# A two-layer block with gathered weights, quantized layers and a long convolution: a new prefix

## The chip, the cores and the metric

One Trainium2 chip, the same program on 8 cores with different slices of the data. The time is the device time of the slowest core in microseconds. The cores don't talk to each other; they share the memory. Core `c` has row group `c // 2` (16 of 64 channels) and column group `c % 2` (512 of 1,024 output columns).

## The reference

```python
# x: (32, 64, 1024); cond, lengths: one integer for each of the 32 batches
W = weights[cond]                                  # (32, 64, 64), 16 sets
h = einsum('bct,bcd->bdt', x, W)
w = (unpack6(qweight0) - zero_point) * scale       # 6-bit codes, (1024, 1024)
x = x + einsum('bsk,nk->bsn', h, w) + bias0
# layer 1: a state-space kernel of length 1024 for each channel
K = 2 * real(sum_n Cs * exp(dt * A * arange(1024)))
u = x * (arange(1024) < length)                    # masked input
y = (causal_conv(u, K) + u * D) * (arange(1024) < length)
# any-precision weights: 4-bit codes through lut4, 8-bit codes through lut8
big = norm(y, axis=-1) > 64
x = x + where(big, y @ w8.T, y @ w4.T) + bias1
```

## The kernel before, in words

Each core runs five in-order instruction streams (TensorE, VectorE, ScalarE, GpSimd, and the SP queue for DMAs; ScalarE's stream also issues DMAs). The order of every stream is written out by hand, and semaphores tie them together. An instruction that waits holds back all that stands behind it in its stream.

Stages, in order of time:

- **Prefix.** `load_quad(j)` brings eight batches of `x`; `mix(j)` multiplies them with the block-diagonal weights `wbd` (16 matmuls); ScalarE's `rows_of_h(j)` copies the result to `h_sb` with its row sums; `turn(j)` transposes it on TensorE (8 transposes); `high_of_h(j)` (ScalarE) and `low_of_h(j)` (VectorE) split it in two parts in `ht`. There are four quads; 0 and 1 make up half h = 0 of the batches. The 6-bit codes arrive as `raw`, VectorE's `unpack` takes them apart, ScalarE's `convert` writes `q_t`.
- **Tiles.** `TILES` lists 16 pairs (h, k): 16 matmuls each give 128 columns of layer 0 for half of the batches. VectorE adds them to `x1t`, after ScalarE's `zero_points(n)` and GpSimd's `add(n)` have put the correction there; GpSimd masks them into `x1m`. Quads 2 and 3 are mixed and turned within the first tiles.
- **The kernel chain.** From the parameters VectorE, GpSimd (`waves`), VectorE (`whole_turns`), GpSimd (phases), ScalarE (`wave`, exponential and sine), GpSimd (`long_and_short`, ends with `e_ok`) make two factors; TensorE's `make_kernels` multiplies them, ScalarE copies, SP stores them to `kpad` and reads Toeplitz blocks (`strips`) back.
- **Convolution.** Four quarters (`conv0` to `conv3`): 96 matmuls, VectorE's `y_sb` with the row mask `mask_row`, 8 transposes, the split into `xc`.
- **Output.** Four blocks of 128 columns, two weight sets each, three products, then the choice by `mask8` and the store.

Beside all of these TensorE makes the layer-1 weights in 44 **units**. A chunk `c` has 8 (the first) or 12 groups and four units (t = 0, 2, 4, 6). A unit is 72 matmuls (48 in chunk 0) of a one-hot matrix `onehot` with a block-diagonal table `bd` into one of two PSUM buffers; VectorE picks the leaf (three predicated copies), ScalarE's `store` writes it to `w1` and frees the buffer. At t = 2 VectorE matches the low words of the next chunk (`matches`, needs `lo_words`), at t = 4 it spreads them into `onehot` (`spread`, needs `hi_words`). After a store at t = 6 ScalarE issues the loads of later chunks. `lo_words` comes partly from `four_dram`, an intermediate that the kernel itself writes to memory. GpSimd's `block_diag` makes `bd` from the lookup table split in three bf16 parts. `AFTER` says how many units stand behind each stage:

```python
AFTER = {"start": 2, "mix0": 2, "mix1": 3, "turned": 2}
AFTER |= {f"ffn{n}": 1 for n in range(NT)}
AFTER |= {f"conv{q}{h}": 1 if h == "a" else (1, 2, 1, 3)[q] for q in range(GROUPS) for h in "ab"}
AFTER |= {f"out{o}{l}{h}": 1 for o in range(2) for l in range(2) for h in "ab"}
```

So 9 units stand ahead of the tiles, 16 in them, 11 in the convolution, 8 in the output.

Of the kernel before, what the change touches and what calls it, by code (L numbers as in the profile page):

```python
# [11 lines left out]
P = 128  # L12
# [22 lines left out]
LO_W = LOW * FIRST * 32  # L35
# [14 lines left out]
def program(nc, ins, out):  # L50
# [8 lines left out]
    w_dram = nc.dram_tensor("w_dram", [B, C * D], F32).ap()  # L59

# [22 lines left out]
    const = packer(region(5), 5)  # L83
    ident = const("ident", [P, P], F32)
    ones = const("ones", [P, P], F32)
    mask_in = const("mask_in", [P, KT, B], F32)
    len_bc = const("len_bc", [P, B], I32)
    tid = const("tid", [P, KT], I32)
    len_row = const("len_row", [P, 1], I32)
# [3 lines left out]
    own_block = const("own_block", [P, GO], F32)  # L93
    own_bf = const("own_bf", [P, GO], BF16)
    bitsel = const("bitsel", [P, 1], I32)
    code_mask = const("code_mask", [P, LOW], I32)
    half_sel = const("half_sel", [P, 1], I32)
    chan0 = const("chan0", [P, 3 * KT], F32)
    nzs = const("nzs", [P, KT], F32)
    bias1 = const("bias1", [P, OT], F32)  # L100
    cond_sb = const("cond_sb", [B, 1], I32)
    hsum = const("hsum", [P, QUADS], F32)
    hsum_seen = const("hsum_seen", [P, 1], F32)
    d_skip = const("d_skip", [P, D // 4], F32)
    shift = const("shift", [P, 1], F32)
    step_no = const("step_no", [P, STEPS], F32)
# [11 lines left out]
    front = packer(r_q, 32)  # L118
    planes = front("planes", [P, 2, LOW - 1, P], I32)
    pairs = front("pairs", [P, 2, 4, P], I32)  # L120
    fours = front("fours", [P, FOURS, P], I32)
    r_h = region(32)
    raw = nc.alloc_sbuf_tensor_at("raw", [P, 4, 3, T // 2], I32, offset=r_h)
# [3 lines left out]
    codes = [nc.alloc_sbuf_tensor_at(f"codes{i}", [P, 4, T // 2], I32, offset=start)  # L127
             for i, start in enumerate((r_h + 24576, r_toep))]
# [11 lines left out]
    xin_w1 = w1[:].rearrange("p l k o -> p (l k) o")[:, :, P:P + T // 4]  # L140

    def x_in(j, i, half):

        if j % 2:
            return xin_w1[:, 4 * i + 2 * half:4 * i + 2 * half + 2, :]
        return xin[i][:, half * 512:(half + 1) * 512]
# [1140 lines left out]
```

## Time and profile before

| | |
|---|---|
| median of 3 runs | 285.22 us (281.87 to 299.21) |
| the profiled execution | 282.41 us, span of its slowest core 280.6 us |
| spans of the 8 cores | 267.4 to 280.6 us |
| granted TensorE clock, mean of each core | 0.907 to 0.962 of full |
| DMA | 32.95 MB, mean 117 GB/s |

Times count from the first instruction of the core, all rows are of core 0, the slowest. "Busy" is the time in which an engine executes; "x" counts instructions. The last three columns of a window are the granted TensorE clock, the busy share of the 16 DMA engines and the GB/s moved. In the rows L768 is a unit's matmuls, L843 a tile's, L794 a mix, L805 a turn, L812 the spreading of the row sums, L878 the convolution, L911 the output.

### The profile page before, as it was taken

How to read it: one execution, taken by the hardware profiler on the slowest of the kernel's cores; microseconds unless marked ns; L12 is line 12 of the kernel's file. 1: busy time of each engine (PE TensorE's matmuls, PEld its weight loads, DVE VectorE, ACT ScalarE, POOL GpSimd, SP SyncE). 2: the span in 40 equal slices, each digit the busy share in tenths (PEclk: the TensorE clock that was granted, in tenths of full speed). 3: DMA queues.
4: the chain of work that ended last, by engine and by line, in shares of the span. 5: the costliest groups of instructions: out<-in, count | busy, mean ns of one | idle time of the engine just before them, and what ended most of it. 6: DMA issues, size and time to landing. Idle time of an engine off the chain costs nothing.

```text
span 280.6 us, 9198 instructions; the slowest of 8 cores (267.4 to 280.6 us)
## 1 busy us (share of the span) xinstructions
PE 216.4 (77%) x4074; PEld 175.1 (62%) x4074; DVE 159.6 (57%) x343; ACT 74.9 (27%) x185; POOL 106.9 (38%) x127
## 2 busy tenths in 40 slices
PE   0040737184099889999999969969998999999994
PEld 0040223174079689999996553925568788888884
DVE  4860698960864755868588392483448676133012
ACT  2312135368214424122221033220433401013000
POOL 2416064962753206555576005500305960002400
PEclk9996586657569999999999979979999999999999
DMA  6798998599620057662633950670020001001011
GB/s 174 224 252 201 265 283 256 194 208 206 224 76 7 5 171 142 146 160 79 140 92 46 341 146 2 174 208 2 19 63 5 22 2 40 2 2 40 0 40 37
DMA packets 34087, 32.95 MB, mean 117 GB/s; under 512 B 6064, under 2 KB 31040, under 8 KB 33792
## 3 DMA queue, kind: packets, MB, share of 16 engines
q1 hardware_dynamic: 27184, 24.76, 31.7%
q10 hardware_dynamic: 6816, 7.47, 11.5%
q8 instruction: 32, 0.52, 0.8%
q0 software_dynamic: 48, 0.13, 0.1%
q14 instruction: 7, 0.06, 0.1%
HBM read 30.06 MB, written 2.30 MB: 115 GB/s over the span
## 4 chain that ended last, share of the span: by engine, by line
PE 59%; DMA 13%; issue 9%; DVE 8%; POOLq 4%; POOL 3%; ACT 1%; SPq 1%; DVEq 1%; ACTq 0%
PE ps L768 19%; PE ps L911 15%; PE ps L843 12%; PE ps L878 9%; DMA mask_row<-in_iota 4%; DMA lo_words<-four_dram 4%; DMA four_dram<-fours 3%; DVE y_sb L1166 3%; DMA bitsel<-in_bitsel 2%; PE ps L887 1%; PE ps L794 1%; POOLq L418 1%; DVE ps L1002 1%; POOL bd L371 1%; PE ps L812 1%
## 5 line engine op out<-in xcount | busy, mean ns | idle before, releaser
L768 PE MATMUL ps<-bd,onehot 128*128 128x36 bf16 x3072 | 85.8, 180 | 38.1 <-DVE onehot L986 16.7
L768 PEld LDWEIGHTS ps<-bd,onehot 128*128 128x128 fp8e4 x3072 | 82.4, 97 | 47.4 <-issue 38.0
L1002 DVE COPY_PREDICATED ps<-hi_words,ps 128x384 f32<-128x384 uint8 (+1 forms) x132 | 51.1, 388 | 34.0 <-PE ps L768 27.1
L627 ACT ACTIVATE w<-ps 128x96 f32<-128x96 f32 (+1 forms) x88 | 16.8, 244 | 131.7 <-DVE ps L1002 130.2
L911 PE MATMUL ps<-xc,w_hi 128*128 128x512 f32 (+1 forms) x144 | 42.9, 373 | 0.0
L371 POOL TENSOR_TENSOR bd<-lutc,own_bf 128x432 bf16<-128x432 bf16 (+1 forms) x33 | 30.2, 941 | 23.8 <-PE ps L768 20.7
L520 POOL TENSOR_TENSOR w_lo<-w,w_hi 128x1024 fp32r<-128x1024 f32 x8 | 19.2, 2421 | 46.5 <-ACT w_hi L649 46.5
L843 PE MATMUL ps<-ht,q_t 128*128 128x256 f32 x256 | 35.2, 291 | 0.0
L878 PE MATMUL ps<-strips,x1m 128*32 128x512 f32 (+3 forms) x336 | 33.0, 495 | 0.2 <-POOL x1m L510 0.2
L843 PEld LDWEIGHTS ps<-ht,q_t 128*128 128x128 f32 x256 | 32.3, 194 | 0.0
L911 PEld LDWEIGHTS ps<-xc,w_hi 128*128 128x128 f32 x144 | 26.1, 189 | 4.4 <-issue 0.2
L911 PE MATMUL ps<-xc,w_lo 128*128 128x512 f32 (+1 forms) x72 | 26.3, 366 | 0.0
L984 DVE TENSOR_SCALAR onehot<-lo_words 128x768 uint16<-128x768 uint16 x70 | 25.9, 441 | 0.8
L492 POOL TENSOR_TENSOR x1t<-x1t,added 128x256 f32<-128x256 f32 x16 | 12.2, 764 | 27.8 <-ACT added L694 27.8
L878 PEld LDWEIGHTS ps<-strips,x1m 128*32 128x32 f32 x336 | 11.7, 111 | 14.5 <-issue 13.1
L510 POOL TENSOR_TENSOR x1m<-x1t,mask_in 128x256 f32<-128x256 f32 x16 | 12.2, 760 | 12.7 <-DVE x1t L1143 9.3
L1166 DVE TENSOR_TENSOR y_sb<-ps,mask_row 128x1024 f32<-128x1024 f32 x4 | 7.6, 1894 | 15.9 <-PE ps L878 15.9
L1143 DVE SCALAR_TENSOR_TENSOR x1t<-ps,chan,x1t 128x256 f32<-128x256 f32 x16 | 10.9, 683 | 7.1 <-POOL x1t L492 4.4
L911 PEld LDWEIGHTS ps<-xc,w_lo 128*128 128x128 f32 x72 | 13.6, 189 | 2.2 <-issue 0.2
L1187 DVE COPY_PREDICATED ps<-mask,ps 128x512 f32<-128x512 int32 (+1 forms) x5 | 2.9, 589 | 21.0 <-PE ps L911 21.0
L794 PE MATMUL ps<-xin,wbd 128*32 128x512 f32 x32 | 5.6, 829 | 10.4 <-DMA wbd<-w_dram 10.4
L957 DVE SCALAR_TENSOR_TENSOR lo_words<-lo_words,code_mask 128x384 int32<-128x384 int32 x10 | 8.3, 833 | 8.4 <-DMA lo_words<-four_dram 8.4
(129 smaller groups left out, 204.4 us busy)
## 6 DMA issues: line engine op xcount, KB each, us to landing
strips<-kpad SPq DMA_DIRECT2D x14, 512.0 KB, 5.4
xin<-in_x SPq DMA_DIRECT2D x8, 512.0 KB, 9.7
w<-in_x SPq DMA_DIRECT2D x8, 512.0 KB, 12.6
raw<-in_q SPq DMA_DIRECT2D x4, 768.0 KB, 12.7
x1t<-in_xt SPq DMA_DIRECT2D x2, 1024.0 KB, 5.2
lo_words<-in_lo_top ACTq DMA_DIRECT2D x10, 192.0 KB, 6.1
lo_words<-four_dram ACTq DMA_DIRECT2D x10, 192.0 KB, 6.6
hi_words<-in_hi ACTq DMA_DIRECT2D x10, 144.0 KB, 5.4
```

The lines of the kernel that those rows point to most:

```text
L371: last = g.tensor_tensor(bd[c % 2][:, part, 0:n, :].rearrange("p k (a l) -> p k a l", a=GO), lutc[:, part, g0:g0 + n, :].unsqueeze(2).to_b ...
L492: g.tensor_tensor(rows_of(n), rows_of(n), added[n % 2][:], ALU.add).then_inc(xb_ok, 1)
L510: g.tensor_tensor(x1m[:, :, k, h * HB:(h + 1) * HB], rows_of(n), mask_in[:, k, h * HB:(h + 1) * HB].unsqueeze(1).to_broadcast([P, D, HB]), ...
L520: g.tensor_tensor(w_lo[:, l, :, s], w1[:, l, :, s], hi.bitcast(F32), ALU.subtract).then_inc(wlo_ok, 1)
L627: last = a.activation(w1[:, l, t:t + 2, s], view[:, :, :, leaf], ACT.Copy)
L768: last = mm(ps[:, 4 + 2 * u + i, k * GO * LW:(k + 1) * GO * LW], onehot[c % 2][:, k, t + i, :], bd[c % 2][:, part, k, :], start=(part == 0 ...
L843: last = mm(ps[:, 2 + n % 2, 0:HR], q_t[:, t, k * P:(k + 1) * P], ht[part][:, t, h * HR:(h + 1) * HR], start=(t == 0 and part == 0), stop= ...
L878: last = mm(banks(0)[32 * i:32 * i + 32, a:b], x1m[:, TOGETHER * q + i, j, :], blocks, start=(j == 0), stop=(b == (j + 1) * P))
L911: last = mm(y, weights, x[:, t, rows], start=(t == 0 and n == 0), stop=(t == KT - 1 and n == 2))
L984: last = ts(o, src, 6 - b, 0x4040, ALU.logical_shift_left, ALU.bitwise_and)
L1002: last = v.copy_predicated(view[:, :, :, 0:w], masks[:, l].unsqueeze(3).to_broadcast([P, 2, k, w]), view[:, :, :, w:2 * w])
L1166: tt(y_sb[:].rearrange("p (k s q) -> p k q s", s=8, q=16), banks(0).rearrange("p (k q s) -> p k q s", s=8, q=16), mask_row[:].rearrange("p ...
```

## The change

- The gather of weights by an indirect DMA, its bounce through memory and the two loads of `wbd` go. Instead VectorE compares the 16 set numbers with `cond`, TensorE multiplies the table `wtab` with the one-hot result (32 small matmuls), ScalarE copies it into `wbd`.
- Small constants come in two packs, `small_all` and `const_all`, instead of 17 loads. The lookup table's first piece now holds chunks 0 and 1. The one-hot words of chunk 1 come ready from memory (`lo_direct`, 960 KB), like those of chunk 0.
- `raw` becomes `q_raw`, which lies in the place of `q_t`: `unpack` is two instructions, `convert` is one. Order of the raw blocks: 0, 2, 1, 3.
- `TILES` takes all k of half 0 first; quads 2 and 3 are mixed after tiles 4 and 6, turned after tiles 5 and 7. Tile 8 waits for all of `ht`. The kernels are made at tile 9 (before: at tile 2).
- VectorE's parameter chain moves from behind the first units to the front. The rest of the kernel chain moves from the prefix to the tiles; `load_quad(3)` waits for `e_ok`, since the chain uses the same memory.
- `block_diag` moves from GpSimd (three multiplications) to ScalarE (four scaled copies), behind the store at t = 6.
- `mask_row` is loaded after the last turn instead of after the last tile. Masking of `x1m` is put off (`X1M_AT`). The second half of `x1t` is loaded early.
- Units: 10 ahead of the tiles, 20 in them, 10 in the convolution, 4 in the output.

```diff
-TILES = [(h, k) for h in range(2) for k in range(KT // 2)] + [(h, k) for k in range(KT // 2, KT) for h in range(2)]
+TILES = [(h, k) for h in range(2) for k in range(KT)]
-MIX_AFTER, TURN_AFTER = {0: 2, 2: 3}, {1: 2, 3: 3}
+MIX_AFTER, TURN_AFTER = {4: 2, 6: 3}, {5: 2, 7: 3}
+X1M_AT = {5: (0, 1), 6: (2, 3), 7: (4, 5), 8: (6, 7), 9: (8, 9)} | {n: (n,) for n in range(10, NT)}
+KERNELS_AT = 9
+RAWS = (0, 2, 1, 3)
-    AFTER = {"start": 2, "mix0": 2, "mix1": 3, "turned": 2}
-    AFTER |= {f"ffn{n}": 1 for n in range(NT)}
-    AFTER |= {f"conv{q}{h}": 1 if h == "a" else (1, 2, 1, 3)[q] for q in range(GROUPS) for h in "ab"}
+    AFTER = {"start": 4, "mix0": 2, "turn0": 1, "mix1": 1, "turned": 2}
+    AFTER |= {f"ffn{n}": 2 if n < NT // 2 and n % 2 else 1 for n in range(NT)}
+    AFTER |= {f"conv{q}{h}": 1 if h == "a" else (1, 2, 1, 2)[q] for q in range(GROUPS) for h in "ab"}
...
 # SP
+            sp.dma_start(small_all[:], ins["small_all"]).then_inc(ld_small, 16)
             sp.dma_start(lut_rest[:, LUT_PIECES[0]], ins["lut"][:, LUT_PIECES[0]]).then_inc(ld_lut, 16)
+            sp.dma_start(wtab[:], ins["wtab"]).then_inc(ld_wtab, 16)
             load_quad(0)
+            sp.dma_start(const_all[:], ins["const_all"]).then_inc(ld_const, 16)
             load_raw(0)
+            load_raw(2)
+            sp.dma_start(lut_rest[:, LUT_PIECES[1]], ins["lut"][:, LUT_PIECES[1]]).then_inc(ld_lut1, 16)
+            load_quad(1)
+            sp.wait_ge(four_st, 16)
+            sp.dma_start(x1t[:, 0:KT // 2], ins["xt"][:, 0:KT // 2]).then_inc(ld_x1t, 16)
+            load_raw(1)
+            load_raw(3)
+            sp.dma_start(x1t[:, KT // 2:], ins["xt"][:, KT // 2:]).then_inc(ld_x1t1, 16)
             load_quad(2)
+            sp.wait_ge(e_ok, 1)
             load_quad(3)
+            sp.wait_ge(ht_mm, QUADS)
+            sp.dma_start(mask_row[:], ins["iota"]).then_inc(ld_iota, 16)
...
 # GpSimd: long_angles, short_angles, long_and_short are the steps of before
+            long_angles()
             for n in range(NT):
+                if n == 2:
+                    short_angles()
+                if n == 4:
+                    long_and_short()
                 if 1 <= n < NT - 1:
                     add(n + 1)
+                for m in X1M_AT.get(n, ()):
+                    masked(m)
...
 # ScalarE
+            def block_diag(c):
+                g0, n = CHUNKS[c]
+                for o in range(GO):
+                    last = a.activation(bd[c % 2][:, :, 0:n, o * LW:(o + 1) * LW], lutc[:, :, g0:g0 + n, :], ACT.Copy,
+                                        scale=own_block[:, o:o + 1])
+                last.then_inc(bd_ok, 1)
...
                 if t == KT - 2:
-                    load_lo(c + 3)
+                    if c >= 1:
+                        load_lo(c + 3)
                     load_hi(c + 2)
+                    act.wait_ge(leaves, v + 1)
+                    block_diag(c + 2)
...
             act.wait_ge(ld_lut1, 16)
             halve(1)
+            store(0)
             next_part(1, 1)
+            store(1)
             next_part(1, 2)
+            store(2)
+            act.wait_ge(fours_ok, 1)
+            act.dma_start(four_dram.rearrange("c p w -> p c w"), fours[:]).then_inc(four_st, 16)
+            store(3)
             rows_of_h(0)
             convert(0)
+            exps()
+            store_all("mix0")
+            high_of_h(0)
+            act.wait_ge(four_st, 16)
+            load_lo(2)
+            load_lo(3)
+            store_all("turn0")
             convert(1)
             rows_of_h(1)
+            store_all("mix1")
             high_of_h(1)
...
                 store_all(f"ffn{n}")
+                if n < 2:
+                    convert(2 + n)
+                if n == 3:
+                    wave()
+                if n == KERNELS_AT:
                     copy_kernels()
...
 # TensorE
+            pe.wait_ge(chosen_ok, 1)
+            pe.wait_ge(ld_wtab, 16)
+            for b2 in range(2):
+                for d in range(D):
+                    last = mm(ps[b2 * C:(b2 + 1) * C, 0, d * PAIRS:(d + 1) * PAIRS], wtab[:, d * C:(d + 1) * C],
+                              chosen[:].rearrange("s (j two) -> s two j", two=2)[:, b2], start=True, stop=True)
             units("start")
+            pe.wait_ge(wbd_ok, 1)
             mix(0)
...
 # VectorE
+            unit(0)
+            unit(1)
+            four_bits()
+            unit(2)
+            unit(3)
+            unpack(0)
+            units("mix0")
+            unpack(1)
...
                 units(f"ffn{n}")
+                if n < 2:
+                    unpack(2 + n)
+                if n == 2:
+                    whole_turns()
```

## Rows read from the trace of the kernel before

**Rows 1.** The profile page, busy time, share and instructions of each engine.

```profile
PE 216.4 (77%) x4074; PEld 175.1 (62%) x4074; DVE 159.6 (57%) x343; ACT 74.9 (27%) x185; POOL 106.9 (38%) x127
```

**Rows 2.** Windows of core 0 by stage: stretch, its length, busy us, clock, DMA.

```profile
0.00:20.00 20.00, 3.04 (x96) 2.96 (x96) 12.89 (x24) 4.71 (x8) 6.56 (x12) 1.00 0.81 217
20.00:45.00 25.00, 8.25 (x128) 4.48 (x132) 14.29 (x53) 9.41 (x20) 10.03 (x8) 0.71 0.94 256
...
80.00:151.20 71.20, 69.23 (x1471) 65.29 (x1468) 47.00 (x108) 19.83 (x61) 33.20 (x43) 0.99 0.42 101
151.20:277.00 125.80, 119.20 (x2002) 88.90 (x2002) 60.83 (x119) 24.70 (x64) 33.10 (x25) 0.97 0.23 65
```

**Rows 3.** The chain that ended last: start us, us, what.

```profile
10.00 8.09 DMA four_dram<-fours
...
18.76 10.49 DMA lo_words<-four_dram
...
82.80 1.85 PE ps L794 x16
...
120.71 2.00 PE ps L843 x16
122.71 1.81 PE ps L768 x72
...
149.81 11.30 DMA mask_row<-in_iota
```

**Rows 4.** Timeline of TensorE (PE): start us, us, what [idle before, releaser].

```profile
30.14 3.64 PE L794 MATMUL ps<-xin,wbd 128*32 128x512 f32 x16 [10.44 <-DMA wbd<-w_dram]
...
163.88 1.97 PE L887 MATMUL ps<-ident,y_sb 128*128 128x128 f32 x8 [2.66 <-DVE y_sb L1166]
```

**Rows 5.** Timeline of ScalarE (ACT), prefix; ACTq are its DMA issues.

```profile
10.49 1.10 ACT L567 ACTIVATE lut_rest<-lut_rest 128x1080 f32<-128x1080 f32 x1 [0.61 <-DMA lut_rest<-in_lut]
...
33.84 1.02 ACT L672 ACTIVATE h_sb<-ps 128x1024 f32<-128x1024 f32 x1 [7.55 <-PE ps L794]
...
39.50 4.27 ACT L599 ACTIVATE q_t<-codes 128x512 fp32r<-128x512 int32 x8 [4.28 <-DVE codes L1028]
...
66.75 1.28 ACT L604 ACT_TABLE_LOAD   x1
...
70.49 1.48 ACT L606 ACTIVATE waves<-waves 128x1536 f32<-128x1536 f32 x1
...
80.06 0.58 ACTq L548 DMA_DIRECT2D lo_words<-in_lo_top  x1
```

**Rows 6.** Timeline of VectorE (DVE), prefix.

```profile
42.56 1.97 DVE L984 TENSOR_SCALAR onehot<-lo_words 128x768 uint16<-128x768 uint16 x7
...
44.72 0.95 DVE L1034 TENSOR_SCALAR w<-waves 128x1536 f32<-128x1536 f32 x1
...
59.49 1.23 DVE L1125 TENSOR_TENSOR ht<-ps,ht 128x1024 fp32r<-128x1024 f32 x1 [2.34 <-ACT ht L679]
60.64 1.33 DVE L1002 COPY_PREDICATED ps<-hi_words,ps 128x384 f32<-128x384 uint8 x3
...
71.58 5.80 DVE L984 TENSOR_SCALAR onehot<-lo_words 128x768 uint16<-128x768 uint16 x7
```

**Rows 7.** Timeline of GpSimd (POOL), prefix.

```profile
12.89 2.27 POOL L397 TENSOR_TENSOR lut_rest<-lut_rest,lutc 128x1080 f32<-128x1080 f32 x1
...
45.76 3.44 POOL L417 TENSOR_TENSOR waves<-waves,w 128x1536 f32<-128x1536 f32 x1 [5.83 <-DVE w L1034]
...
72.05 1.06 POOL L475 TENSOR_TENSOR waves<-waves,par 128x512 f32<-128x512 f32 x1 [4.25 <-ACT waves L606]
...
77.31 1.47 POOL L481 TENSOR_TENSOR e_long<-waves,w 128x512 f32<-128x512 f32 x1
```

**Rows 8.** The profile page, DMA issues: count, KB each, median us from issue to landing.

```profile
xin<-in_x SPq DMA_DIRECT2D x8, 512.0 KB, 9.7
...
lo_words<-four_dram ACTq DMA_DIRECT2D x10, 192.0 KB, 6.6
```

More of the change, by code:

```diff
@@ L593, in convert @@
             def convert(n):
-                gi, half = divmod(n, 2)
-                s = slice(half * 512, (half + 1) * 512)
+                gi, half = divmod(RAWS[n], 2)
                 act.wait_ge(code_un, n + 1)
-                for v in range(4):
-                    last = a.activation(q_t[:, 4 * gi + v, s], codes[n % 2][:, v, :], ACT.Copy, bias=-32.0)
-                last.then_inc(code_cv, 1)
+                low = q_raw[:, 4 * gi:4 * gi + 4, half * 512:(half + 1) * 512].bitcast(U16)
+                a.activation(q_t[:, 4 * gi:4 * gi + 4, half * 512:(half + 1) * 512],
+                             low.rearrange("p v (w two) -> p v w two", two=2)[:, :, :, 0], ACT.Copy,
+                             bias=-32.0).then_inc(code_cv, 1)
             def wave():
@@ L1005, in unit @@
                 last.then_inc(picked, 1)
-                if t == (2 if c < EARLY else 0):
+                if c + 1 < DIRECT:
+                    if t == 0:
+                        matches(c + 1, range(0, 3))
+                    elif t == 2:
+                        matches(c + 1, range(3, LOW))
+                elif t == (2 if c < EARLY else 0):
                     matches(c + 1)
@@ L1100, in _ @@
             fraction(fr2[:], wdt[:], 0.5 / TAU, t1[:]).then_inc(angles_ok, 1)
-            for n in range(2):
-                unpack(n)
-            for n, vi in enumerate(spans["mix0"]):
-                unit(vi)
-                if n == 0:
-                    whole_turns()
-                unpack(2 + n)
-            dve.wait_ge(ld_const, 16 * 8)
+            flat, s = lutc[:].rearrange("p s g l -> p s (g l)"), LUT_PIECES[0]
+            dve.wait_ge(lut_hi, 1)
+            tt(lut_rest[:, s], lut_rest[:, s], flat[:, 0, s], ALU.subtract).then_inc(lut_ok, 1)
+            dve.wait_ge(lut_hi, 2)
+            tt(lut_rest[:, s], lut_rest[:, s], flat[:, 1, s], ALU.subtract).then_inc(lut_ok, 1)
+            matches(0, range(LOW))
+            dve.drain()
+            spread(0)
+            dve.drain()
+            unit(0)
[6 more added lines that the diff above has]
+            unpack(1)
+            dve.wait_ge(ld_const, 16)
             tt(mask_in[:], tid[:].unsqueeze(2).to_broadcast([P, KT, B]),
@@ L1126, in low_of_h @@
                    ALU.subtract).then_inc(ht_lo, 1)
-            first_of_mix1, *others = spans["mix1"]
-            unit(first_of_mix1)
-            dve.wait_ge(code_cv, 4)
             low_of_h(0)
-            for vi in others:
-                unit(vi)
+            units("turn0")
+            units("mix1")
             low_of_h(1)
```

375 lines of the change are left out of this document (147 added, 228 removed).

## The prediction

> **What bounds the kernel now.** I read the engine totals first. TensorE is busy for 77% of the span, no other engine for more than 57% [rows 1], so time goes where TensorE does not run. The windows by stage show where: from 0 to 45 us it is busy for 11.3 us, from 80.0 to 151.2 (the sixteen tiles) for 69.2 of 71.2, and from 151.2 to 277.0 (convolution and output) for 119.2 of 125.8 [rows 2]. The last 3.6 us are the tail. So the prefix, up to T0 = 80 where the first tile starts, is worth three fifths of its length in idle TensorE; behind it almost only TensorE's own work and a few holes are left. The chain of waits gives the unit prices: a full chunk's unit of 72 matmuls costs 1.81 us and a tile 2.00 [rows 3]. One hole is the `mask_row` load: it is issued when the tiles end and takes 11.30 us [rows 3], and the first eight transposes start 2.66 us late behind the `y_sb` that needs it [rows 4].
>
> **The count of units.** Ten units instead of nine stand ahead of tile 0, twenty instead of sixteen in the tile stage, fourteen instead of nineteen behind it. Behind the tiles this takes 5 x 1.81 = 9.05 us away, provided nothing else is late there; in the tile stage it adds 4 x 1.81 = 7.2.
>
> **Behind the tiles.** 125.8 - 9.05 - 2.66 (`mask_row` now waits only for the last `turn`) = 114.1. ScalarE now also builds the block-diagonal tables. One falls into convolution 2, where it can hold up the stores; fewer units per quarter give a little back. I take these two together as -0.6, with bounds of -2.5 and +2. So 113.5, and 3.6 of tail. Unknown until now was ScalarE's price for one table: four activations of 128x324. Activations of 128x512 take 4.27/8 = 0.53 each and short ones some 0.2, so 0.8 to 2.1 per table; I take 1.6, nearer to the wide row [rows 5].
>
> **When tile 0 starts.** Write L for the landing of the second lookup-table piece. Ahead of it the SP queue now has the small constants, the first piece, `wtab`, quad 0 (2.10 MB), the second constant pack and two raw blocks (1.57 MB), with the piece 4.6 MB. ScalarE's queue moves 2.1 MB beside it. At the 217 and 256 GB/s of the windows [rows 2] 6.7 MB take 26 to 31 us; I take L = 27, with 24 to 32 as bounds. ScalarE waits for this piece before its first store, and the two PSUM buffers are then full, so units 2 and 3, and mix 0 behind them, wait for L. That wait is new. The one-hot weight product replaces gather, bounce and reload; its 32 small matmuls, its copy (some 1 us of ScalarE) and the parameter chain, moved to the front of VectorE, all end before L. They cost nothing for as long as L is late.
>
> From L: two halving steps of 1.0 each (1.10 for 1,080 columns, now 972 [rows 5]), GpSimd's subtraction 2.1 (2.27 for 1,080 [rows 7]), part 1 with 1.0 and a store 0.5: 5.6; unit 3: 7.2; mix 0 at 3.64 [rows 4]: 10.8. Meanwhile ScalarE does part 2 (8.3), issues `four_dram` at 9.0, and builds a table to 11.7. Then the row copy 1.3, convert 1.9 (before, 4 x 0.53), the exponentials with a table load 1.9, two stores, and the high half 1.0 [rows 5] bring it to 18.3. `four_dram` takes 8.1 us [rows 3] and lands at 17, so it is just covered here. Only now ScalarE issues `lo_words` for chunk 2, at 19.5. It lands 6.6 us later as the page has it [rows 8], 10.5 us later as in the crowded stretch of the chain [rows 3]. The second value is the nearer, because `four_st` releases 5.8 MB on SP at the same moment; from 5 to 14 is possible, and I take 8: 27.5.
>
> VectorE stands in that wait inside unit 5, and queued behind it are the unpacking (two instructions; four took 1.6, I take 1.5 between 0.6 and 3), the masks 0.9, the low half 1.23 and unit 6's pick 1.33 [rows 6]: 32.5. Behind that, ScalarE's store, convert 1.9, rows 1.3, then turn 1 on TensorE; ScalarE itself goes on with store 7, three DMA issues (1.8, from 0.58 for one [rows 5]) and a table 1.6, then the high half, and VectorE the low half: L + 43 to 44. So T0 = 27 + 44 = 71, with 66 to 78 as bounds. Against 80 the prefix gives 9 us back, with one unit more done in it.
>
> **The tiles.** Covered, this stage is TensorE's own work: 71.2 + 7.2 - 2.5 of present holes = 76 us. I do not expect it covered. The kernel chain now runs inside the tiles, and each link stands at a fixed place in an in-order queue:
> - VectorE's `whole_turns` (0.95 [rows 6]) comes after the unit of tile 2. Counting VectorE's queue from T0 (five picks of 1.33, a spread, two matches, two unpackings, three tiles of 0.68) it ends at T0 + 18 (16 to 19).
> - GpSimd's `short_angles` waits for it: 3.44 [rows 7] and 1.04 for the damping, to T0 + 22.5. `add(3)` stands behind it, and VectorE's tile 3 behind `add(3)`.
> - ScalarE's `wave` comes after the stores of tile 3. Those need 0.7 + 0.7 + 1.33 + spread 2.3 + 1.33, then store, DMA issues, table and zero point 4.4: +10.8. `wave` runs from T0 + 33.3 to 38.5 (table loads 1.28 twice, three activations; 66.75 to 71.97 in the present trace [rows 5]). The row copy of mix 2 stands behind it, so turn 2 waits to T0 + 40, where TensorE was free at 32.
> - GpSimd's `long_and_short` takes 6.7 us (72.05 to 78.78 [rows 7]) to T0 + 45; `add(5)` stands behind it.
> - SP loads quad 3 only after `e_ok`. A load takes 9.7 us in the median of the page, in a crowd [rows 8]; alone 2.1 MB at 256 GB/s take 8.2. Mix 3 starts at T0 + 54, and TensorE was free at 46.
> - Mix 1.9, unit 1.8, tile 7 2.0, turn 1.1; beside and behind it ScalarE's table and issues, then high 1.0 and low 1.2: tile 8 starts at T0 + 65.
> - Eight tiles with a unit each, 8 x 3.81, and the kernels' eight matmuls 1.1: T0 + 97.
>
> So the stage takes 97 us instead of 71, of which some 21 are idle.
>
> **The sum.** 71 + 97 + 113.5 + 3.6 = 285.1 us of span against 280.6. With the 1.8 us around the span that makes 286.9 against 282.4 of the profiled execution. That execution lies 2.8 us under the median of 285.2, so I put the time at 286. Terms: prefix -9, tiles +26 (7 of it moved work), behind -12.3.
>
> **Two rules of the Trainium skill.** VectorE's eight spreading instructions took 1.97 us for seven once and 5.80 for seven another time [rows 6], the second while GpSimd ran its five long multiplications [rows 7]. The Trainium skill, "SBUF — State Buffer", section "SBUF: two separate sides", calls this an exclusive lock on one shared port pair, held for a whole instruction; by it, moving the tables off GpSimd frees VectorE in the convolution, and `long_angles` beside tile 0 costs VectorE up to 4 us there. The rows agree with both directions; the sum without them is the one above.
>
> **The rivals.**
> - *Cover (faster), 270.* The gates fall earlier than I count, because VectorE is ahead of TensorE in the first tiles and ScalarE reaches `wave` without waiting for picks. Then `e_ok` comes some 16 us earlier, both holes close: 286 - 16 = 270. For it: `wave` needs only 0.95 + 4.5 us of work before it, and VectorE is busy for 47 of 71 us [rows 2, 6, 7]. Against: `add(3)` stands behind `short_angles` in one queue.
> - *Crowded queue (slower), 296.* After `four_st` SP's burst shares the 16 DMA engines with ScalarE's `lo_words`. L comes at 32 and the words take 14 us instead of 8: +5 and +6, less 1 of overlap, 296. It ends slower than now from about L + lo = 40 (35 in my sum). For it: in the crowd `lo_words` took 10.5 [rows 3]. Against: ScalarE's queue is nearly empty then.
> - *The clock falls in the holes (slower), 291.* TensorE's granted clock was 0.71 of full in the window from 20 to 45, where it was busy a third of the time, and 0.99 in the tiles [rows 2]. Two holes of 8 us may bring it to the level of 1.2 GHz; a mix took 3.64 there [rows 4] against 1.85 [rows 3], so mix, turn and two units behind each hole lose 4 to 5: 291. The Trainium skill, "TensorE: Matmul & The Clock Gate", Part 1, says an idle array goes back to half rate; by that rule this one happens.
>
> **How the numbers follow.** Forecast 286 (280 to 291): 0.42. Cover: 0.24. Crowded queue: 0.20. Clock: 0.14. A measurement of this kernel can tell 2%, 5.7 us: faster is below 279.5, slower above 290.9. Faster: all but 0.02 of the cover, 0.02 of the forecast's lower tail: 0.24. Slower: 0.19 of the crowded queue, 0.07 of the clock, 0.05 of the forecast: 0.31. Same: 0.45. The range is 271 to 298: it takes in most of the cover and the bounds of T0, and leaves out 0.1 on either side.
>
> **What would show it.** First tile at 66 to 78. ScalarE's first store comes just behind the halving of the second piece, and mix 0 some 7 us after that piece has landed; a mix 0 ahead of the piece would refute the wait on L. In the tiles two holes are to be seen, ahead of the turn of quad 2 (ended by ScalarE's row copy) and ahead of mix 3 (ended by the load of quad 3), and tile 8 some 65 us after tile 0. Behind the last tile 113 to 115 us to the last matmul, and the transposes right behind `y_sb`. I am wrong if the tile stage takes under 85 us, or if the first tile comes before 62.

## The result, and the profile after

| | before | after |
|---|---|---|
| median of 10 runs each, us | 283.41 (280.75 to 299.21) | 303.71 (301.97 to 309.94) |
| profiled execution, us | 282.41 | 303.84 |
| its slowest span, us | 280.6 | 302.0 |

The ratio is 1.074, 95% interval 1.069 to 1.079: slower by 7.4%. The forecast was 286 with a range of 271 to 298, so the time lies 5.7 us above its upper end. In some runs of both kernels one die had a lower clock and was longer; ratios leave these out, and where this left a single run of before beside an experiment, the table below has no ratio.

The engine totals and the windows of the changed kernel, core 0 (to compare with [rows 1, 2]; the borders are the first tile 73.6, tile 8 at 144, convolution 0 at 183.6):

```profile
PE 228.6 (76%) x4138; PEld 187.3 (62%) x4138; DVE 147.0 (49%) x340; ACT 95.5 (32%) x219; POOL 73.2 (24%) x92
```

```profile
0.00:20.00 20.00, 9.62 (x160) 9.45 (x160) 10.79 (x50) 7.57 (x15) 0.85 (x6) 1.00 0.89 269
20.00:45.00 25.00, 11.70 (x293) 9.06 (x294) 17.08 (x34) 13.18 (x30) 4.97 (x6) 1.00 0.75 229
45.00:73.60 28.60, 13.23 (x295) 10.64 (x292) 10.41 (x26) 8.70 (x17) 6.28 (x25) 0.64 0.77 214
73.60:144.00 70.40, 49.16 (x1043) 43.91 (x1042) 36.38 (x81) 26.57 (x57) 25.22 (x25) 0.85 0.25 55
144.00:183.60 39.60, 33.25 (x716) 32.51 (x716) 25.12 (x60) 13.29 (x41) 14.73 (x20) 0.93 0.43 104
183.60:298.80 115.20, 111.59 (x1642) 81.68 (x1642) 46.32 (x90) 26.16 (x60) 21.15 (x12) 0.96 0.26 68
```

Before, the tiles were the best stage: TensorE worked for 69.2 of 71.2 us. Now they take 110 us, with 27.6 us idle, 21.2 of it in the first eight tiles, and the granted clock is lower too. Convolution and output are 11 us shorter. The prefix, where TensorE had been idle most, became 6.4 us shorter on this core and 2.5 us in the mean. As a table of stages (core 0; in brackets the mean of the eight cores; the border of tile 8 is the spreading of the row sums, 0.4 us ahead of its matmuls):

| us | before | forecast | after |
|---|---|---|---|
| to the first tile | 79.9 (75.9) | 71 | 73.5 (73.4) |
| first tile to tile 8 | other order | 65 | 70.4 (69.8) |
| tile 8 to convolution 0 | other order | 32 | 39.8 (38.5) |
| whole tile stage | 71.5 (72.2) | 97 | 110.2 (108.3) |
| convolution 0 to the end | 129.2 (126.6) | 117.1 | 118.3 (115.5) |
| span | 280.6 (274.7) | 285.1 | 302.0 (297.2) |

The chain that ended last, from which its long waits and the work behind them are taken (start us, us, what; answers to [rows 3]):

```profile
7.07 18.91 DMA lut_rest<-in_lut
...
44.36 13.32 DMA lo_words<-four_dram
...
121.85 8.67 DMA w<-in_x
130.66 3.59 PE ps L778 x16
...
159.44 2.02 ACT bd L538 x4
163.74 2.96 PE ps L832 x16
166.70 2.08 PE ps L745 x72
170.00 13.53 DMA strips<-kpad
183.66 10.45 PE ps L864 x96
```

TensorE's timeline shows the same places as holes (last bracket: idle us ahead, and what ended it; L789 is a turn, L778 a mix, L832 a tile, L745 a unit, L864 the convolution):

```profile
102.09 2.08 PE L745 MATMUL ps<-bd,onehot 128*128 128x36 bf16 x72 [3.39 <-DVE onehot L971]
104.00 3.37 PE L832 MATMUL ps<-ht,q_t 128*128 128x256 f32 x16
114.25 1.98 PE L789 MATMUL ps<-const_all,h_sb 128*128 128x128 f32 x8 [6.88 <-ACT hsum_seen L651]
...
130.66 3.59 PE L778 MATMUL ps<-w,wbd 128*32 128x512 f32 x16 [8.67 <-DMA w<-in_x]
...
163.74 2.96 PE L832 MATMUL ps<-ht,q_t 128*128 128x256 f32 x16 [2.75 <-DVE x1t L1124]
...
183.66 2.79 PE L864 MATMUL ps<-strips,x1m 128*32 128x512 f32 x12 [3.44 <-DMA strips<-kpad]
```

The holes that end at 114.3 and 130.7 were in the forecast. That of 3.39 us, which ends at 102.1, was not: VectorE stood in tile 3's sum for GpSimd's `add(3)`, which is queued behind `short_angles`, so the spreading that the next unit needs came late:

```profile
97.46 0.70 DVE L1124 SCALAR_TENSOR_TENSOR x1t<-ps,const_all,x1t 128x256 f32<-128x256 f32 x1 [5.47 <-POOL x1t L443]
```

The hole that ends at 163.7 was not in the forecast either, and its origin lies on two other engines (ScalarE, then VectorE):

```profile
157.93 0.82 ACTq L505 DMA_DIRECT2D lo_words<-four_dram  x1
158.78 0.60 ACTq L512 DMA_DIRECT2D hi_words<-in_hi  x1
159.44 2.02 ACT L538 ACTIVATE bd<-lutc,small_all 128x324 bf16<-128x324 bf16 x4 [1.73 <-issue]
161.35 0.58 ACT L671 ACTIVATE added<-hsum_bc,const_all,nzs 128x256 f32<-128x256 f32 x1
161.83 1.09 ACT L587 ACTIVATE kernels<-ps 32x128 f32<-32x128 f32 x4
```

```profile
162.96 0.17 DVE L1136 TENSOR_TENSOR kernels<-kernels,small_all 128x4 f32<-128x4 f32 x1 [5.67 <-ACT kernels L587]
163.04 0.65 DVE L1124 SCALAR_TENSOR_TENSOR x1t<-ps,const_all,x1t 128x256 f32<-128x256 f32 x1
```

TensorE had finished the kernels at 149.3. ScalarE's 1.09 us copy stands behind the stores of tile 9, three DMA issues, a table and a zero point, and starts at 161.8. VectorE stands 5.67 us in front of it with its queue full of sums and picks. SP, which stores the kernels and reads the strips back, begins with the strips at 166.0, and convolution 0 waits for them on core 0. On the other seven cores what ended this wait (0.6 to 2.7 us) was GpSimd's last masking of `x1m`, a link that the forecast did not price.

### The profile page after: what moved, and what is told of

Same layout as the page of the kernel before. It is cut to its first block, busy times and chain, and to the rows that moved or that the text cites. A ratio compares the mean times of both kernels' runs of the same rounds, so it can differ in the third digit from the quotient of the medians.

```text
span 302.0 us, 9301 instructions; the slowest of 8 cores (292.8 to 302.0 us)
## 1 busy us (share of the span) xinstructions
PE 228.6 (76%) x4138; PEld 187.3 (62%) x4138; DVE 147.0 (49%) x340; ACT 95.5 (32%) x219; POOL 73.2 (24%) x92
## 4 chain that ended last, share of the span: by engine, by line
PE 42%; DMA 18%; issue 12%; DVE 10%; ACT 7%; SPq 3%; POOL 2%; POOLq 2%; DVEq 2%; ACTq 1%
PE ps L897 15%; PE ps L864 12%; PE ps L745 10%; DMA lut_rest<-in_lut 6%; DMA strips<-kpad 4%; DMA lo_words<-four_dram 4%; DMA w<-in_x 3%; DVE ps L987 3%; DVE y_sb L1151 3%; DVE onehot L969 2%; PE ps L832 2%; ACT bd L538 2%; PE ps L873 1%; ACT q_t L572 1%; PE ps L778 1%
## 5 line engine op out<-in xcount | busy, mean ns | idle before, releaser
L745 PE MATMUL ps<-bd,onehot 128*128 128x36 bf16 x3072 | 85.9, 181 | 21.1 <-ACT w L601 12.6
L745 PEld LDWEIGHTS ps<-bd,onehot 128*128 128x128 fp8e4 x3072 | 82.9, 98 | 29.0 <-issue 15.2
L987 DVE COPY_PREDICATED ps<-hi_words,ps 128x384 f32<-128x384 uint8 (+1 forms) x132 | 50.8, 388 | 29.4 <-PE ps L745 22.5
L832 PE MATMUL ps<-ht,q_t 128*128 128x256 f32 x256 | 37.3, 302 | 2.8 <-DVE x1t L1124 2.8
L864 PE MATMUL ps<-strips,x1m 128*32 128x512 f32 (+3 forms) x336 | 35.8, 524 | 4.3 <-DMA strips<-kpad 3.4
L832 PEld LDWEIGHTS ps<-ht,q_t 128*128 128x128 f32 x256 | 34.3, 206 | 2.9 <-DVE x1t L1124 2.9
L864 PEld LDWEIGHTS ps<-strips,x1m 128*32 128x32 f32 x336 | 14.6, 116 | 18.9 <-issue 17.1
L538 ACT ACTIVATE bd<-lutc,small_all 128x324 bf16<-128x324 bf16 (+1 forms) x44 | 21.9, 582 | 11.1 <-issue 9.4
L789 PE MATMUL ps<-const_all,h_sb 128*128 128x128 f32 x32 | 6.3, 358 | 23.0 <-ACT hsum_seen L651 23.0
L969 DVE TENSOR_SCALAR onehot<-lo_words 128x768 uint16<-128x768 uint16 x63 | 22.8, 432 | 0.7
L1124 DVE SCALAR_TENSOR_TENSOR x1t<-ps,const_all,x1t 128x256 f32<-128x256 f32 x16 | 10.9, 680 | 24.2 <-POOL x1t L443 23.0
L443 POOL TENSOR_TENSOR x1t<-x1t,added 128x256 f32<-128x256 f32 x16 | 12.1, 762 | 34.4 <-ACT added L671 34.2
L789 PEld LDWEIGHTS ps<-const_all,h_sb 128*128 128x128 f32 x32 | 5.2, 217 | 23.4 <-issue 16.3
L943 DVE SCALAR_TENSOR_TENSOR lo_words<-lo_words,small_all 128x384 int32<-128x384 int32 x9 | 5.5, 614 | 16.7 <-DMA lo_words<-four_dram 16.7
```

The lines of the kernel that those rows point to most:

```text
L443: g.tensor_tensor(rows_of(n), rows_of(n), added[n % 2][:], ALU.add).then_inc(xb_ok, 1)
L538: last = a.activation(bd[c % 2][:, :, 0:n, o * LW:(o + 1) * LW], lutc[:, :, g0:g0 + n, :], ACT.Copy, scale=own_block[:, o:o + 1])
L745: last = mm(ps[:, 4 + 2 * u + i, k * GO * LW:(k + 1) * GO * LW], onehot[c % 2][:, k, t + i, :], bd[c % 2][:, part, k, :], start=(part == 0 ...
L789: last = nc.tensor.transpose(turned_in(j)[:, k * P:(k + 1) * P], cols, ident[:])
L832: last = mm(ps[:, 2 + n % 2, 0:HR], q_t[:, t, k * P:(k + 1) * P], ht[part][:, t, h * HR:(h + 1) * HR], start=(t == 0 and part == 0), stop= ...
L864: last = mm(banks(0)[32 * i:32 * i + 32, a:b], x1m[:, TOGETHER * q + i, j, :], blocks, start=(j == 0), stop=(b == (j + 1) * P))
```

## The experiments

Thirteen kernels, twelve of them in the table; the last, with `mask_row` early, starts from the kernel before. The others start from the changed kernel. The time of a run is the median of 4 to 10. Stage times are means of the eight cores of the profiled run; "first half" is first tile to tile 8, "second half" tile 8 to convolution 0, "rest" convolution 0 to the end. After has 73.4, 69.8, 38.5 and 115.5 us in its four stages.

| edit | run, us | ratio to before (95%) | to first tile | first half | second half | rest |
|---|---|---|---|---|---|---|
| copy of the kernels first | 300.84 | 1.062 (1.055 to 1.069) | 73.3 | 69.6 | 35.0 | 117.7 |
| chain early | 285.95 | 1.012 (1.003 to 1.020) | 76.7 | 48.9 | 38.4 | 115.0 |
| phases early, wave and products stay | 296.93 | 1.049 (1.041 to 1.057) | 73.0 | 63.6 | 38.6 | 115.7 |
| quad 3 in quad 2's place | 298.19 | 1.054 (1.048 to 1.061) | 73.5 | 63.1 | 41.6 | 115.6 |
| table piece early | 302.16 | - | 72.2 | 69.2 | 38.9 | 115.4 |
| low words on SP, first | 296.39 | 1.041 (1.031 to 1.051) | 65.6 | 69.7 | 39.0 | 116.1 |
| chain early, copy first | 284.87 | 1.009 (0.999 to 1.019) | 76.5 | 49.0 | 36.0 | 116.6 |
| the same, kernels at tile 2 | 285.50 | - | 76.8 | 52.8 | 35.4 | 114.7 |
| that, tables on GpSimd | 287.28 | - | 78.6 | 49.2 | 38.1 | 114.5 |
| four edits | 276.90 | 0.974 (0.965 to 0.983) | 69.5 | 49.7 | 35.9 | 116.7 |
| four edits, kernels at tile 2 | 281.64 | 0.987 (0.976 to 0.997) | 69.9 | 53.6 | 35.5 | 114.5 |
| four edits, diagonals first | 272.15 | 0.965 (0.946 to 0.984) | 64.7 | 50.3 | 35.5 | 116.2 |

**Copy first.** ScalarE copies the kernels ahead of the stores of tile 9, and VectorE adds the skip term ahead of that tile's sum:

```diff
 # ScalarE
+                if n == KERNELS_AT:
+                    copy_kernels()
                 store_all(f"ffn{n}")
-                if n == KERNELS_AT:
-                    copy_kernels()
```

> The changed kernel with one move: at tile 9 ScalarE copies the kernels before the stores of that tile's unit, and VectorE adds the skip term before tile 9's own addition. Theory (fixed places in in-order queues): in the changed kernel's trace the kernels' matmuls end at 149.3 us but the copy starts only at 161.8 and the skip term at 163.0; with the copy first it comes at about 151, so the 2.75 us hole ahead of tile 12 and the 3.44 us hole ahead of convolution 0 go, and with the slower clock behind each hole the span falls by 7 to 10 us, to 292 to 295. Rival (the Toeplitz loads themselves are slow, 9.5 us each in a crowd, and SP's own gates on the tiles set their time): convolution 0 starts where it does, span within 2 us of 302.

The copy came at 149.60 instead of 161.83, the hole ahead of tile 12 went on all cores, and the second half fell by 3.5 us. The run gained 2.9, not the 7 to 10 expected. Ahead of convolution 0 TensorE still waits up to 2.5 us, on most cores for the last masking of `x1m`, and the rest of the span became 2.2 longer (why, see the last section). So the late copy is a cause, but the smaller part.

**Chain early.** All of the kernel chain goes back to the prefix: GpSimd's angles ahead of its parameter work, VectorE's `whole_turns` between units 4 and 5, ScalarE's `wave` behind its loads of the low words, GpSimd's products at once.

```diff
 # ScalarE
             load_lo(2)
             load_lo(3)
+            wave()
...
-                if n == 3:
-                    wave()
```

> The changed kernel with the whole kernel chain put into idle time of the prefix: GpSimd's long and short angles ahead of its parameters, VectorE's rounding between units 4 and 5, ScalarE's exponentials and sines behind the second load of low words, GpSimd's products right behind the parameters. Theory (the chain's places in the tiles cost the time): e_ok comes at 60 to 65 us instead of 119, quad 3 is there early, tile 8 starts some 46 us behind tile 0 instead of 71, span 302 - 25 = 277, with 272 to 283 as bounds. Rival (the tile stage is held up by ScalarE's heavier load of tables, stores and DMA issues, or by the clock): tile 8 stays at 65 or more behind tile 0 and the span at 296 or more.

This is the main cause: 17.8 us of 20.3, though less than the 25 expected. The first half fell from 69.8 to 48.9. On core 0 the holes of 3.39 and 8.67 us are gone, that of 6.88 is 1.07, and no part of this stage is at 1.2 GHz any more, where in after 20.5 us of it were. Mix 3 follows the tile's unit without a wait:

```profile
110.71 2.15 PE L830 MATMUL ps<-ht,q_t 128*128 128x256 f32 x16
112.80 1.92 PE L776 MATMUL ps<-w,wbd 128*32 128x512 f32 x16
...
144.97 2.81 PE L830 MATMUL ps<-ht,q_t 128*128 128x256 f32 x16 [1.62 <-DVE x1t L1124]
```

The mix takes 1.92 us here and 3.59 behind the hole. The hole of the late copy is still there (last row). The first tile came 3.3 us later. On core 0 the low words landed 1.5 us later, and VectorE's next instructions, beside GpSimd's last products (57.2 to 61.4), took 1.5 us more. The rows are first of this kernel, then of the changed one:

```profile
59.19 1.09 DVE L941 SCALAR_TENSOR_TENSOR lo_words<-lo_words,small_all 128x384 int32<-128x384 int32 x1 [14.99 <-DMA lo_words<-four_dram]
60.20 1.48 DVE L1012 TENSOR_SCALAR q_raw<-q_raw 128x1024 uint16<-128x1024 uint16 x1
```

```profile
57.70 0.62 DVE L943 SCALAR_TENSOR_TENSOR lo_words<-lo_words,small_all 128x384 int32<-128x384 int32 x1 [16.66 <-DMA lo_words<-four_dram]
58.24 0.42 DVE L1014 TENSOR_SCALAR q_raw<-q_raw 128x1024 uint16<-128x1024 uint16 x1
```

**Phases early.** Only the angles and `whole_turns` go to the prefix; `wave`, the products and quad 3 stay where they were.

```diff
 # VectorE
-            units("mix0")
+            unit(4)
+            whole_turns()
+            unit(5)
             unpack(1)
```

> Only the first two links moved: long angles, rounding and short angles in the prefix; ScalarE's exponentials and sines stay behind tile 3's stores and GpSimd's products at tile 4. Theory: without short_angles in its queue GpSimd's addition for tile 3 is on time, VectorE keeps up, and ScalarE reaches its exponentials some 10 us earlier (tile 0 + 23 instead of + 34). So the products end at tile 0 + 35 instead of + 45, and the span falls by 10 to 12 us to 290 to 292. Rival (ScalarE reaches them no earlier, as its tables and stores set its pace): less than 4 us.

The run gained 6.8 us, not 10 to 12, of which 6.2 us lie in the first half: two gates of the chain (T0 + 18 and T0 + 23) are worth three tenths of what the early chain gave there. The hole of 3.39 us went, and `wave` ended at T0 + 33.5 instead of 39.4, 6 us earlier and not 10. `wave` and its products in their fixed places, and quad 3 behind them, are worth the other 14.7 us.

**Quad 3 in quad 2's place.** The load no longer waits for `e_ok` but for mix 2. The maskings of `x1m` are put off by two tiles.

```diff
-            sp.wait_ge(e_ok, 1)
             load_quad(3)
```

> The changed kernel, but quad 3 is loaded into the place of quad 2 once mix 2 has read it, instead of waiting for the kernel chain; the masking of x1m starts two tiles later. Theory: the chain and its holes stay, but mix 3 no longer waits for a load of 11 us behind e_ok. Mix 2 ends at tile 0 + 25, the load lands near + 37, and mix 3 is then held by the low half of quad 2 (+ 48 instead of + 57): span 302 - 9 to 11 = 291 to 293. Rival (the load is hidden anyway, since turn 2 and the picks behind the chain set mix 3): within 2 us of 302.

The hole ahead of mix 3 went; that ahead of turn 2 stayed (7.21 us, ended by ScalarE's row sums). The run gained 5.5 us where 9 to 11 were expected: the first half 6.7 less, the second 3.1 more, with the masking later.

**The second table piece early**, ahead of quad 0:

```diff
+            sp.dma_start(lut_rest[:, LUT_PIECES[1]], ins["lut"][:, LUT_PIECES[1]]).then_inc(ld_lut1, 16)
             load_quad(0)
```

> The changed kernel with one edit: the second lookup-table piece is loaded ahead of quad 0 instead of behind it. In the changed kernel that piece landed at 26.0 us, ScalarE's halving began at 26.0, mix 0 at 33.1 and the first tile at 73.5. If the prefix is set from the landing of that piece (my term L), the piece now lands near 20, mix 0 follows quad 0 (28 to 30) and the first tile comes 3 to 6 us earlier, at 68 to 70; the run takes 298 to 301 us. Rival: the order of transfers is a zero-sum matter, since the same bytes stand ahead of the chunk-2 words; then the low words still land at 55 to 58, the first tile stays at 72 to 75, and the run takes 302 to 305 us.

Mix 0 came at 26.9 instead of 34.4 (means), the first tile only 1.2 us sooner, and the run took 302.2 us: the expectation missed, the rival's figures came. The landing of this piece, my L, starts a chain of waits that is no longer than VectorE's and ScalarE's own queue: ScalarE's `convert` and the issue of the low words stood at 40.35 and 44.39, against 40.31 and 44.36.

**Low words on SP.** SP issues chunk 2's two loads right behind its wait for `four_dram`, ahead of the 5.8 MB that the wait releases. ScalarE had issued them at 43.7 and 44.4, when SP's burst, issued from 40.2 on, was under way.

```diff
 # SP
             sp.wait_ge(four_st, 16)
+            sp.wait_ge(oh_ok, 1)
+            sp.dma_start(lo_words[0][:, 1, 0:n * 32], top).then_inc(ld_lo[0], 16)
+            sp.dma_start(lo_words[0][:, 0, 0:n * 32], four).then_inc(ld_lo[0], 16)
             sp.dma_start(x1t[:, 0:KT // 2], ins["xt"][:, 0:KT // 2]).then_inc(ld_x1t, 16)
```

> The changed kernel with one edit: the two loads of chunk 2's low words are issued by SyncE as soon as four_dram is stored, ahead of the x, raw and quad 2 loads that the same wait releases, instead of by ScalarE behind its exponentials and the high half. With the second lookup-table piece early, mix 0 came 5.2 us sooner and the first tile only 1.6, so my term L is not what sets the prefix; the words that landed 13.3 us after their issue, beside SyncE's burst, are. If that is so, they now land near 50 instead of 57.7, VectorE waits 8 to 10 us instead of 16.7, the first tile comes at 67 to 69 instead of 73.5, and the run takes 297 to 300 us. Rival: the burst was needed first (x for tile 0, the raw blocks behind it), or the words are slow by their own scattered form and not by the crowd; then the first tile stays at 72 to 75 and the run takes 302 to 305 us.

The same words, issued 1.6 us earlier, took 5.79 us instead of 13.32 (chain of this run):

```profile
36.15 6.00 DMA four_dram<-fours
42.17 0.58 SPq L296
42.79 5.79 DMA lo_words<-four_dram
48.61 0.62 DVE lo_words L948
```

VectorE's wait fell from 16.7 to 5.8 us, and the first tile came 7.8 us earlier. So it was the crowd, not the form of the transfer. The run took less than the 297 to 300 us expected. What it leaves open is the queue: the loads moved ahead of the burst and from ScalarE's queue to SP's in one edit, and no run separates the two.

**Chain early and copy first.** Both edits.

> The run with the chain early, and in addition the copy of the kernels ahead of ScalarE's other work of tile 9 and the skip term ahead of VectorE's. Alone, the copy gave 2.9 us of 303.7 and the early chain 17.8. If the two holes are separate places, they add up: 281 to 284 us, and tile 8 to convolution 0 takes 34 to 36 us instead of 37.6 to 40.8. Rival: with the chain early the copy hole was already covered by the strips' landing, and the time stays within 1 us of 286.

The two are nearly additive in their stages (first half 49.0, second 36.0), but the whole gained 1 to 2 us only (284.9 where 281 to 284 were expected), within the uncertainty; as above the rest of the span took back part.

**The kernels at tile 2**, with both edits:

```diff
-KERNELS_AT = 9
+KERNELS_AT = 2
```

> The changed kernel with three edits: the whole kernel chain (phases, wave, products) stands in the idle time of the prefix as in the run with the chain early; ScalarE copies the kernels ahead of its other work of that tile; and the kernels' matmuls come at tile 2 instead of behind tile 8, so that the strips are loaded during tiles 3 to 15. My theory: what was left of the slow down in the run with the early chain (285.95 us) is the late copy of the kernels and, behind it, the strips that land after the last tile; with both covered, the last eight tiles take 32 us instead of 37.6 and the convolution 112 to 114, so the run takes 275 to 279 us and beats the kernel before by 2 to 3%. Rival: the strips' 13.5 us come from 16 engines that are full anyway, so they push back other transfers of the tile stage by as much (quad 3, chunk words) and the time stays at 283 to 286.

Missed: the second half fell only from 36.0 to 35.4, the first grew by 3.8. ScalarE's copy and the kernels' matmuls now stand ahead of unit stores; a hole of 2.87 us, ended by a store, ends at 98.7 on core 0.

**Tables back on GpSimd** (last two lines of the cut) instead of on ScalarE (its first line), in the kernel just above:

```diff
-                    block_diag(c + 2)
+                if n in TABLE_AT:
+                    block_diag(TABLE_AT[n])
```

> The run with the kernels at tile 2, with the block-diagonal tables of the lookup built by GpSimd again at its old places instead of by ScalarE. It tells what this part of the change costs or gives by itself. I put it at -0.6 us behind the tiles and at 1.6 us per table on ScalarE's path in the prefix. By that, GpSimd's tables cost or give less than 2 us: 274 to 280. Rival 1: the tables on ScalarE (22 us of its time, two of them on the path to the first tile and one on the path to tile 8) are what keeps the prefix long; then this run is 3 to 6 us faster than its partner. Rival 2: GpSimd's long multiplications hold up VectorE's spreading again (5.8 us against 2.0 for the group in the kernel before), and the convolution takes 3 to 8 us more.

This part of the change is worth 1% at most: mean span 280.4 against 279.7, runs 287.3 against 285.5. Inside it stages go opposite ways: with the tables on GpSimd the first tile comes 1.8 us later and the second half is 2.7 longer, but the first half is 3.6 shorter. GpSimd is slower at the tables (27.1 us of GpSimd, 20.3 of ScalarE), and beside it VectorE's spreading takes 548 ns instead of 419; ScalarE's queue is freer, which is the likely reason for the first half, though no run shows it alone. Neither rival came true: the run is not faster, and convolution and output are as long (114.5 against 114.7). The rows are first of this kernel, then of its partner:

```profile
L976 DVE TENSOR_SCALAR onehot<-lo_words 128x768 uint16<-128x768 uint16 x63 | 30.1, 548 | 0.7
L360 POOL TENSOR_TENSOR bd<-lutc,own_bf 128x432 bf16<-128x432 bf16 x30 | 27.1, 929 | 35.0 <-PE ps L752 35.0
```

```profile
L967 DVE TENSOR_SCALAR onehot<-lo_words 128x768 uint16<-128x768 uint16 x63 | 21.9, 419 | 0.7
L537 ACT ACTIVATE bd<-lutc,small_all 128x324 bf16<-128x324 bf16 x40 | 20.3, 591 | 12.1 <-issue 6.1 <-DVE ps L985 3.4 <-PE ps L743 2.4
```

**The kernel before with `mask_row` early.** From before, one edit of the change alone:

```diff
+            sp.wait_ge(ht_mm, QUADS)
+            sp.dma_start(mask_row[:], ins["iota"]).then_inc(ld_iota, 16)
             for d in range(D):
```

> The kernel before with one edit of the change: mask_row is loaded once the last turn has been done instead of once the last tile has. In the kernel before it landed 11.3 us after its issue, and the eight transposes began 2.66 us late on core 0. By my term the hole of 2.66 us goes on the cores that show it, and the run takes 280 to 282 us against 283.4. Rival: the slowest core is not one whose end this hole sets, or convolution 0 then waits for the strips; then the time is the same within 0.5 us.

281.75 us, against 283.41 for before in ten runs of another group: too little to call. The mechanism is clear all the same. Before, cores 0 and 7 waited 2.66 and 2.74 us; now none does. Core 0's transposes, which answer to [rows 4]:

```profile
156.26 1.09 PE L887 MATMUL ps<-ident,y_sb 128*128 128x128 f32 x8
```

**Four edits**: chain early, copy first, table piece early, low words on SP.

> Chain early, copy first, second lookup-table piece ahead of quad 0, low words of chunk 2 issued by SyncE: the four edits together, kernels made at tile 9. If the last edit takes 5 us out of the prefix, as its own run should show, and the table piece 1 to 1.5, this run takes 275 to 278 us and is 2 to 3% faster than the kernel before. Rival: in the prefix the early chain takes the place of the wait (ScalarE's wave and GpSimd's products, 5 to 7 us each, stood in it), so the first tile stays at 73 to 76 and the run takes 281 to 285 us.

276.9 us, 2.6% faster than before. The first tile came at 69.5, later than the 65.6 with the low words alone. On core 0, GpSimd's diagonals for the row sums stood behind the chain's last product:

```profile
60.71 1.26 POOL L431 TENSOR_TENSOR e_long<-waves,w 128x512 f32<-128x512 f32 x1
...
61.97 1.19 POOL L438 TENSOR_SCALAR diag<-const_all,hsum 128x128 f32<-128x128 f32 x2
...
62.62 1.38 PE L799 MATMUL ps<-diag,const_all 128*128 128x128 f32 x4 [5.21 <-POOL diag L438]
```

**Four edits, kernels at tile 2.**

> The same four edits with the kernels made at tile 2 instead of at tile 9, which spreads the strips' loads over tiles 3 to 15. Behind the early chain alone this moved 2 us out of the last eight tiles and put 3.8 us into the first eight. I expect it within 1.5 us of its partner with the kernels at tile 9: 276 to 284 us. Rival: with the prefix shorter, the strips' transfers meet quad 2 and the raw blocks, and this run is 2 us or more slower than its partner.

Worse than its partner by 4.7 us, outside the 1.5 expected. In the mean of the cores it is 1.7 only: the first half again took 3.9 more, and the rest 2.2 less.

**Four edits, diagonals first.**

```diff
 # GpSimd
-            long_and_short()
             for j in range(2):
                 diagonal(j)
+            long_and_short()
```

> The run with the four edits, with one thing moved: GpSimd makes the two diagonals for the row sums of half 0 ahead of the kernel chain's last products instead of behind them. In the four-edit run TensorE's spreading of the row sums waited 5.2 us for them (they came at 62.0, right behind the products) and the first tile started at 69.8, against 65.1 where the low words alone were early. If the place in GpSimd's queue is what the early chain costs in the prefix, TensorE no longer waits there, the first tile comes 2 to 4 us earlier (66 to 68) and the run takes 273 to 275 us. Rival: ScalarE's wave, 5.2 us in front of its row copy of quad 1, costs it; then the diagonals come hardly sooner, the first tile stays at 69 to 70, and the run takes 276 to 278.

272.15 us, a ratio of 0.965 to before: the fastest of all. Nothing waits at the spreading now, and the first tile is back at 64.7:

```profile
56.62 1.19 POOL L436 TENSOR_SCALAR diag<-const_all,hsum 128x128 f32<-128x128 f32 x2 [0.58 <-issue]
...
57.52 1.14 PE L799 MATMUL ps<-diag,const_all 128*128 128x128 f32 x4
```

So the early chain's price in the prefix was its place in GpSimd's queue here, not ScalarE's `wave`. In the run with the chain early alone the diagonals were not late; its price there is in the rows above.

## Why the prediction was wrong

The sum was 16.9 us short of the span (285.1 against 302.0). Step by step:

- **"Eight tiles with a unit each, 8 x 3.81, and the kernels' eight matmuls 1.1": failed, 7.8 us.** This is the step that breaks the forecast most. I took this half as covered and put every wait in it at nothing, without a reason. Of the moved step I counted the matmuls, not ScalarE's copy behind them nor who queues behind it. The half took 39.8 us, not 32: a hole of 2.75, then one of 3.44 ahead of convolution 0 (the strips on core 0, the last masking of `x1m` on the others), and TensorE at the lower clock behind the first. The run with the copy first shows 3.5 us of it; of the 3.0 us that it is still above my 32, 1.6 are the wait ahead of convolution 0 (means of the cores).
- **"The tiles", the gates: right in mechanism, 5.4 us short.** `whole_turns` ended at T0 + 18.4 (18 forecast), `phase` at T0 + 23 (22.5), `wave` ran from T0 + 34.2 to 39.4 (33.3 to 38.5), `e_ok` came at T0 + 45.6 (45). The hole of 3.39 us behind `add(3)` I did not have, but turn 2 started at T0 + 40.7 all the same (40 forecast). Then quad 3 took 11.4 us from its first issue, not 8.2, and mix 3 behind it 3.59, not 1.9; tile 8 came at T0 + 70.4, not 65. The run with the chain early shows that this serial chain costs 21 us in the tiles.
- **"When tile 0 starts": the size nearly right, in part by luck, the reason half wrong.** L was 26.0 (27), T0 73.5 (71). The low words took 13.3 us, not 8, and the rest of the chain was 1.8 us shorter than I had it. The early L and the shorter chain hid half of that miss. That L sets T0 is refuted: with mix 0 earlier by 7.5 us, the first tile gained 1.2. What sets it is the low words behind a burst, at 7.8 us.
- **"Behind the tiles": right in mechanism, 1.2 us short.** 118.3 against 117.1 on core 0, 115.5 in the mean; the transposes stood right behind `y_sb`. Convolution 0 took 10.45 us behind its hole, where at full clock it takes 7.92: more than the missing 1.2, so other terms gave some back. ScalarE's table was mis-sized at 1.6 us: it is 2.02.
- **The sharing of VectorE and GpSimd.** With the tables on GpSimd the spreading took 548 ns, with them on ScalarE 419, over all stages. In the convolution alone it is 355 and 354 in this pair, 360 and 354 before and after. That moving the tables frees VectorE there is not borne out. It does in the prefix (354 ns with ScalarE's tables, 754 with GpSimd's, means of the cores) and in the tiles (462 and 535). The rule of the Trainium skill ("SBUF — State Buffer", section "SBUF: two separate sides") agrees with the first pair; no row here shows its effect in the convolution.
- **The rivals.** I gave the crowded queue 0.20 and the clock 0.14 as ways that exclude each other, at 296 and 291. Both happened, together with the forecast's holes. The crowd was there (13.3 us), with an early L. The granted clock fell to 0.64 of full in the window from 45 to 73.6 and to 0.85 up to tile 8, the mean of stretches at 2.4 and at 1.2 GHz; mix 3, turn 2, a tile, tile 12 and convolution 0 took 3.59, 1.98, 3.37, 2.96 and 10.45 us, against 1.92, 1.13, 2.15, 2.15 and 7.92 at full clock: 7.1 us in all. The rule of the Trainium skill ("TensorE: Matmul & The Clock Gate", Part 1) that an idle array goes back to half rate agrees with this: each of the five stands behind a hole, the tile at 104.0 with one unit in between. Cover, at 0.24, was as far off as could be: `e_ok` came at the time that I had worked out.

Added at my own prices the two rivals give 286 + 10 + 5 = 301, above the upper end of 298 and still under 303.7. What neither they nor the range held is the uncovered second half, 7.8 us.

## What to carry to other kernels

A chain of small steps on several engines belongs where the engine that bounds the kernel is idle already; put between its work at fixed places of in-order queues, a hand-over that comes late costs it. When such a step is moved, follow it past the matmuls to the last copy, store and reload, and ask at each link who queues behind it. Transfers that someone waits for go ahead of the burst that the same event releases, and rivals that don't exclude each other are added before the range is set.

## What had not been expected of the hardware

A load of 2 x 192 KB took 13.3 us beside a burst of 5.8 MB from another queue and 5.8 us when issued just ahead of it, from the burst's own queue. The first tile came 7.8 us earlier by that.

Convolution and output took 115.5 us in after, 117.7 with the copy first and 116.7 with the four edits, in the mean of the cores. Two things in the traces account for nearly all of this: TensorE's holes in this stage (2.1, 3.5 and 2.5 us) and its time at 1.2 GHz (4.7, 6.4 and 5.8 us), of which I count half as lost. Many of the holes wait for no engine and no data that the profile shows, as this one of core 0 in after:

```profile
216.37 1.48 PE L745 MATMUL ps<-bd,onehot 128*128 128x36 bf16 x44 [2.28 <-issue]
```

The DMA records show what else happens there. In all fifteen traces 74 such holes of 1.5 to 3.9 us lie behind the start of convolution 0, and each of them ends 2.2 to 2.8 us after a packet of 16 KB has started on the queue of kind "instruction" (q8, 32 packets in a span). So TensorE most likely waits for its own instructions. How often a core meets this differs, and with it the stage: 113.2 to 119.0 us in the fastest kernel, 113.4 to 122.0 with the copy first.
